# Row maxima written straight into the rows that are transposed, and both layer norms on ScalarE

**Profile.** The page is one execution under the profiler, slowest core; times in us unless marked ns, Lnnn a source line. Parts: engine busy times, 40 slices in busy tenths (PEclk is TensorE's granted clock), DMA queues, the critical chain, the costliest instruction groups (busy, mean ns, idle before and its releaser), DMA issues.

```text
span 167.4 us, 2694 instructions
## 1 busy us (share of the span) xinstructions
PE 133.9 (80%) x835; PEld 114.8 (69%) x835; DVE 121.7 (73%) x302; ACT 90.8 (54%) x204; POOL 100.8 (60%) x131
## 2 busy tenths in 40 slices
PE   4859649997878893669995798999999999998500
PEld 3634438665756772548994797999999999998400
DVE  5698885849799989744379589888768886777600
ACT  3138728484653521104966077667777778888000
POOL 7874989999082273657996420256446565660590
PEclk9999956999999998555699699999999999999975
DMA  4505999995000010001474899401000000004104
GB/s 138 121 16 105 258 339 333 343 338 180 2 0 0 0 36 32 32 32 48 105 176 97 298 419 417 184 28 39 27 28 25 28 25 4 0 2 136 56 0 127
DMA packets 19273, 19.15 MB, mean 114 GB/s; under 512 B 1953, under 2 KB 17100, under 8 KB 18618
## 3 DMA queue, kind: packets, MB, share of 16 engines
q1 hardware_dynamic: 16834, 11.57, 24.2%
q0 software_dynamic: 2048, 7.24, 12.3%
q10 hardware_dynamic: 376, 0.16, 0.3%
HBM read 7.82 MB, written 6.42 MB: 85 GB/s over the span
## 4 chain that ended last, share of the span: by engine, by line
PE 48%; DVE 24%; POOL 10%; issue 6%; DMA 4%; ACT 4%; POOLq 1%; DVEq 0%
PE bank L1238 16%; PE bank L1252 14%; PE bank L1025 4%; DVE sumT L770 4%; DVE nmax L754 3%; PE bank L1076 3%; DMA xnT<-y_slots 3%; POOL x_slots L492 2%; DVE x_mem L693 2%; DVE k_blk L960 2%; PE bank L1036 2%; DVE nm_cols L763 2%; PE bank L1219 2%; PE bank L1207 2%; PE bank L1061 1%
## 5 line engine op out<-in xcount | busy, mean ns | idle before, releaser
L526 POOL DMA_INDIRECT y_slots<-y_rows,probs_mem x26 | 25.6, 983 | 26.0 <-DVE y_rows L947 21.4
L960 DVE TENSOR_TENSOR k_blk<-bank,k_blk 128x512 fp32r<-128x512 f32 x42 | 28.7, 684 | 8.0 <-ACT k_blk L659 8.0
L654 ACT ACTIVATE bank<-bank,bias_cols 128x256 f32<-128x256 f32 x64 | 25.9, 446 | 15.5 <-PE bank L1238 15.1
L1252 PE MATMUL bank<-k_blk,w_hl 128*128 128x256 f32 x192 | 30.5, 297 | 4.2 <-DVE k_blk L960 3.9
L1252 PEld LDWEIGHTS bank<-k_blk,w_hl 128*128 128x128 f32 x192 | 25.6, 196 | 6.7 <-issue 5.5
L659 ACT CAST k_blk<-bank 128x512 fp32r<-128x512 f32 x42 | 25.1, 601 | 0.0
L479 POOL TENSOR_TENSOR w_hl<-w_raw,w_hl 128x512 fp32r<-128x512 f32 x16 | 20.0, 1272 | 0.0
L1238 PE MATMUL bank<-x_hi,w_hl 128*128 128x256 f32 x64 | 16.7, 328 | 0.0
L492 POOL DMA_INDIRECT x_slots<-x2n,place x12 | 11.8, 987 | 7.3 <-DVE place L826 4.4
L1076 PE MATMUL bank<-probs_mem,v_blk 128*128 128x256 f32 x64 | 15.5, 383 | 0.1
L1238 PE MATMUL bank<-xT_hi,w_hl 128*128 128x256 f32 x64 | 15.2, 300 | 0.0
(11 more groups left out here) (176 smaller groups left out, 304.8 us busy)
## 6 DMA issues: line engine op xcount, KB each, us to landing
w_raw<-in_L_ffn_W SPq DMA_DIRECT2D x16, 256.0 KB, 5.8
x_slots<-blank SPq DMA_DIRECT2D x1, 3300.0 KB, 16.1
q_st<-w_hl POOLq DMA_DIRECT2D x2, 1024.0 KB, 5.6
w_dyn<-w_hl POOLq DMA_DIRECT2D x2, 1024.0 KB, 7.7
probs_mem<-x_slots SPq DMA_DIRECT2D x13, 132.0 KB, 2.4
w_last<-w_hl POOLq DMA_DIRECT2D x1, 1024.0 KB, 8.9
x_mem<-in_x SPq DMA_DIRECT2D x2, 256.0 KB, 4.1
y_slots<-y_rows,probs_mem POOLq DMA_INDIRECT x26, 2.2
```

What stands on the lines that cost most here:

```text
L526: pool.indirect_dma_start(y_slots[:], bass.IndirectOffsetOnAxis(ap=x_in[:, n, s, P:P + 1].bitcast(U32), axis=0), y_rows[:, n % 4, s, :], N ...
L654: act.activation(bank[j % RING][:, cols], bank[j % RING][:, cols], ACT.Gelu_apprx_tanh, bias=b1_of(st, c0 + k)).then_inc(gelu_done, 1)
L960: dve.tensor_tensor(hid_lo[:, j % RING, :], bank[j % RING][:], hid_hi[:, j % RING, :].bitcast(F32), ALU.subtract).then_inc(lo_ready, 1)
L1252: ins = pe.matmul(bank[5 - st % 2][:, 0:BS], weights_of(st, a)[:, w], h[:, j % RING, k * BS:(k + 1) * BS], start=(c0 + k == 0 and m == 0), ...
```

**Timings so far.**

- median of 3 runs: 169.17 us (167.83 to 170.3)
- profiled execution: 169.31 us, span 167.4 us
- busy in the span: PE 133.9 us (80%), DVE 121.7 (73%), POOL 100.8 (60%), ACT 90.8 (54%)
- chain that ended last, by engine: PE 48%, DVE 24%, POOL 10%, issue 6%, DMA 4%, ACT 4%
- mean granted TensorE clock: 0.9 of full

**Reference program.**

```python
x = x + xattn(layernorm(x), ctx_1024, mask, Wq, bq, Wkv, bkv, Wo, bo)   # x (4, 256, 128), ctx (4, 64, 128), 16 heads
x = x + ffn(layernorm(x), Wg, bg, W1, b1, W2, b2)                       # 8 experts, top 2, hidden 512

def _layernorm(x, axis=-1, eps=1e-05):
    m = jnp.mean(x, axis=axis, keepdims=True)
    v = jnp.var(x, axis=axis, keepdims=True)
    return (x - m) / jnp.sqrt(v + eps)

# in xattn
attn = jnp.einsum('bhqd,bhkd->bhqk', Q, K) * scale
attn = jnp.where(key_padding_mask[:, None, None, :], -jnp.inf, attn)
attn = jax.nn.softmax(attn, axis=-1)
out = jnp.einsum('bhqk,bhkd->bhqd', attn, V)
# in ffn
gate_probs = jax.nn.softmax(x @ Wg + bg, axis=-1)
_, top_idx = jax.lax.top_k(gate_probs, k)
...
h = jax.nn.gelu(jnp.einsum('bsf,efh->bseh', x, W1) + b1)
expert_out = jnp.einsum('bseh,ehf->bsef', h, W2) + b2[None, None]
return jnp.einsum('bsef,bse->bsf', expert_out, selected)
```

**Modification.** The negated maxima are reduced directly into `nm_cols`, rounded, and the remainder is no longer formed, nor are the ones in the key rows that picked it up. The fill of `nm_cols` goes from GpSimd to VectorE, and most of the fill of `v_blk` from VectorE to GpSimd. Both layer norms go from VectorE to ScalarE, as an activation with a scale column (`rstd`) and a shift column (minus mean times `rstd`); GpSimd forms the shift with two more small instructions. In ScalarE's order the second norm of batch b - 2 stands ahead of the exponentials of batch b.

```diff
+        shift1 = sb("shift1", [P, T])
-        nmax = sb("nmax", [P, T, HEADS])
...
-            def rstd(mv, rs, lo, hi):
+            def rstd(mv, rs, shift, lo, hi):
                 link(pool.tensor_scalar(rs[:, lo:hi], mv[:, lo:hi, 1], EPS, 1.0, ALU.add, ALU.mult))
-                return pool.tensor_tensor(rs[:, lo:hi], rs[:, lo:hi], minus_half[:, lo:hi], ALU.pow)
+                link(pool.tensor_tensor(rs[:, lo:hi], rs[:, lo:hi], minus_half[:, lo:hi], ALU.pow))
+                link(pool.tensor_scalar(shift[:, lo:hi], mv[:, lo:hi, 0], -1.0, 1.0, ALU.mult, ALU.mult))
+                return pool.tensor_tensor(shift[:, lo:hi], shift[:, lo:hi], rs[:, lo:hi], ALU.mult)
...
             link(own_ones(1))
-            link(own_ones(1 + GH))
...
-            link(pool.memset(nm_cols[:].bitcast(F32), 0.0))
-            pool.memset(nm_cols[:, :, :, 0:1].bitcast(F32), 1.0).then_inc(fill_ready, 1)
-            pool.wait_ge(fill_ready, 1)
-            pool.memset(v_blk[:, BH:B, :], 0.0).then_inc(v_filled, 1)
+            pool.memset(v_blk[:, 1:B, :], 0.0).then_inc(v_filled, 1)
...
+            def first_norm(h):
+                act.wait_ge(rstd1_ready, h + 1)
+                for t in range(h * TH, (h + 1) * TH):
+                    act.activation(xn[:, t, :], x_sb[:, t, :], ACT.Identity, bias=shift1[:, t:t + 1],
+                                   scale=rstd1[:, t:t + 1]).then_inc(xn_ready, 1)
...
+            def second_norm(b):
+                act.wait_ge(rstd2_ready, b + 1)
+                for t in range(TB * b, TB * (b + 1)):
+                    act.activation(x2n[:, t, 0, 0:D] if b < RB else x2n_last[:, t - RT, :], x1[:, t, :], ACT.Identity,
+                                   bias=shift2[:, t:t + 1], scale=rstd2[:, t:t + 1]).then_inc(x2n_ready, 1)
...
             keys_hi(0)
+            first_norm(0)
             keys_hi(1)
             xnT_of(0)
...
             k_blocks(3)
+            first_norm(1)
             nm_rows(0)
             xnT_of(1)
             for b in range(B):
+                if b >= 2:
+                    second_norm(b - 2)
                 exps(b)
                 if b >= 2:
                     x2T_of(b - 2)
...
                 sums_of(b)
+            second_norm(2)
             x2T_of(B - 2)
+            second_norm(3)
...
-                    dve.tensor_reduce(nmax[:, TB * b + t, 8 * half:8 * half + 8],
-                                      bank[half][:].rearrange("p (a k) -> p a k", k=SK), AX.X, ALU.max,
+                    dve.tensor_reduce(nm_cols[:, TB * b + t, G // 2 * half:G // 2 * (half + 1), 1:1 + GH],
+                                      bank[half][:].rearrange("p (g j k) -> p g j k", g=G // 2, k=SK), AX.X, ALU.max,
                                       negate=True).then_inc(max_read, 1)
-            def max_parts(b):
...
-                link(dve.tensor_copy(nm_cols[:, t, :, 1:1 + GH], rows))
-                dve.tensor_tensor(nm_cols[:, t, :, 1 + GH:1 + 2 * GH], rows, nm_cols[:, t, :, 1:1 + GH].bitcast(F32),
-                                  ALU.subtract).then_inc(nm_ready, 1)
...
             for b in range(B):
                 if b + 1 < B:
                     maxima(b + 1, 0)
-                if 2 <= b < B - 1:
-                    second_norm(b - 2)
                 if b + 1 < B:
                     maxima(b + 1, 1)
-                    max_parts(b + 1)
...
             def max_rows(b):
-                pe.wait_ge(nm_ready, b + 1)
+                pe.wait_ge(max_read, 2 * TB * (b + 1))
```

More of the change, by code:

```diff
@@ L150, in build @@
         rstd2 = sb("rstd2", [P, T])
+        shift2 = sb("shift2", [P, T])
         x2n = sb("x2n", [P, RT, TOP, ROW])
@@ L230, in build @@
         q_done, q_hi, q_lo = sem("q_done"), sem("q_hi"), sem("q_lo")
-        s_done, max_read, nm_ready = sem("s_done"), sem("max_read"), sem("nm_ready")
+        s_done, max_read = sem("s_done"), sem("max_read")
         nmT_done, nmT_ready = sem("nmT_done"), sem("nmT_ready")
@@ L417, in _ @@
             link(own_ones(1))
-            link(own_ones(1 + GH))
             pool.wait_ge(var1, 1)
-            rstd(mv1, rstd1, 0, TH).then_inc(rstd1_ready, 1)
+            rstd(mv1, rstd1, shift1, 0, TH).then_inc(rstd1_ready, 1)
             pool.wait_ge(rstd1_ready, 1)
@@ L438, in _ @@
             pool.wait_ge(var1, 2)
-            rstd(mv1, rstd1, TH, T).then_inc(rstd1_ready, 1)
-            link(pool.memset(nm_cols[:].bitcast(F32), 0.0))
-            pool.memset(nm_cols[:, :, :, 0:1].bitcast(F32), 1.0).then_inc(fill_ready, 1)
-            pool.wait_ge(fill_ready, 1)
-            pool.memset(v_blk[:, BH:B, :], 0.0).then_inc(v_filled, 1)
+            rstd(mv1, rstd1, shift1, TH, T).then_inc(rstd1_ready, 1)
+            pool.memset(v_blk[:, 1:B, :], 0.0).then_inc(v_filled, 1)
             pool.wait_ge(v_cleared, 1)
@@ L483, in second_rstd @@
                 pool.wait_ge(var2, b + 1)
-                rstd(mv2, rstd2, TB * b, TB * (b + 1)).then_inc(rstd2_ready, 1)
+                rstd(mv2, rstd2, shift2, TB * b, TB * (b + 1)).then_inc(rstd2_ready, 1)
             def send(b):
@@ L690, in norm_stats @@
                 return ins
-            def normalise(dst, src, mv, rs, t):
-                return dve.tensor_scalar(dst[:, t, :], src[:, t, :], mv[:, t, 0:1], rs[:, t:t + 1],
-                                         ALU.subtract, ALU.mult)
             def first_stats(h):
@@ L698, in first_stats @@
                 norm_stats(x_sb, mv1, h * TH, (h + 1) * TH).then_inc(var1, 1)
[L700 to L705, removed]
+            dve.memset(nm_cols[:].bitcast(F32), 0.0).then_inc(fill_ready, 1)
+            dve.wait_ge(fill_ready, 1)
+            dve.memset(nm_cols[:, :, :, 0:1].bitcast(F32), 1.0).then_inc(fill_ready, 1)
+            dve.memset(v_blk[:, 0:1, :], 0.0).then_inc(v_cleared, 1)
             dve.wait_ge(index_ready, 6)
@@ L716, in _ @@
                             .to_broadcast([P, G, 3, 32])).then_inc(rep_ready, 1)
-            first_norm(0)
             dve.wait_ge(ld_wq, 16)
@@ L753, in maxima @@
                     dve.wait_ge(s_done, n + 1)
-                    dve.tensor_reduce(nmax[:, TB * b + t, 8 * half:8 * half + 8],
-                                      bank[half][:].rearrange("p (a k) -> p a k", k=SK), AX.X, ALU.max,
+                    dve.tensor_reduce(nm_cols[:, TB * b + t, G // 2 * half:G // 2 * (half + 1), 1:1 + GH],
+                                      bank[half][:].rearrange("p (g j k) -> p g j k", g=G // 2, k=SK), AX.X, ALU.max,
                                       negate=True).then_inc(max_read, 1)
-            def max_parts(b):
-                dve.wait_ge(max_read, 2 * TB * (b + 1))
-                t = slice(TB * b, TB * (b + 1))
-                rows = nmax[:, t, :].rearrange("p t (g j) -> p t g j", g=G)
-                link(dve.tensor_copy(nm_cols[:, t, :, 1:1 + GH], rows))
-                dve.tensor_tensor(nm_cols[:, t, :, 1 + GH:1 + 2 * GH], rows, nm_cols[:, t, :, 1:1 + GH].bitcast(F32),
-                                  ALU.subtract).then_inc(nm_ready, 1)
             def normed_values(b):
@@ L782, in residual @@
                 norm_stats(x1, mv2, TB * b, TB * (b + 1)).then_inc(var2, 1)
[L784 to L788, removed]
             def largest(b):
@@ L828, in _ @@
             q_lo_of(0, range(G))
+            dve.wait_ge(fill_ready, 2)
             for t in range(TB):
                 maxima(0, t)
-            dve.wait_ge(fill_ready, 1)
-            max_parts(0)
-            first_norm(1)
             dve.wait_ge(v_done, 1)
@@ L859, in _ @@
                     choose(0)
-                if b == B - 1:
-                    second_norm(b - 2)
                 if b >= 1:
@@ L868, in _ @@
             places(1)
-            second_norm(2)
             residual(3)
@@ L873, in _ @@
                             before[:, RT, :].unsqueeze(2).to_broadcast([P, E, PARTS])).then_inc(counts_ready, 1)
-            second_norm(3)
             places(2)
@@ L1141, in _ @@
                 scores(0, n)
-            pe.wait_ge(fill_ready, 1)
+            pe.wait_ge(fill_ready, 2)
             max_rows(0)
```

**Forecast.** Bound: the stages before 76.7 us, where TensorE waits in turn for VectorE, ScalarE and GpSimd. Attention ending 0.2 us later plus 0.5 us in the last chain made 0.7 us, less slack +0.5 us: 169.6 us, between 166.8 and 172.0.

**After the run.** New time over old: 1.0426, so slower.

The changed kernel takes 176.62 us (median of 4 runs, 175.4 to 179.09) against 168.96 us before (4 runs, 167.83 to 170.3): a ratio of 1.0426, 95% interval 1.0291 to 1.0562. It is slower. The ratio goes by the fast runs alone, so the slow run of 179.09 us is not in it and it is not the quotient of the two medians. The profiled execution took 175.53 us, its span is 173.7 us.

What follows compares the result with a forecast made beforehand.

Steps and rivals of the forecast that it cites:

- That feed-forward and start only shift with what lies before: Little moves at the start; the feed-forward begins once the last batch is normed and should only shift with it.
- The forecast of 11.0 us: At the start: ScalarE's four first norms, about 0.3 us each, end near 11.0 us; VectorE's ended at 10.96 us.
- 1.5 us gained by step 2: Loop over batches: 0.5 us from the maxima's split plus 1.0 us from cast and subtraction, gained as step 2 begins.
- 1.73 us cast: VectorE, step 1 of the loop: VectorE loses this cast; TensorE's own matmuls hide half of the saving.
- That the exponentials must wait for the norm in ScalarE's queue: Step 2: second norm of batch b - 2 precedes batch b's exponentials, which start 1.3 us later than before.
- That attention would end only 0.2 us later: End of attention: TensorE waits for exponentials in steps 2 and 3, giving back the gain; end 0.2 us later.
- 0.5 us for the shift in the last chain: Between GpSimd's power and the first feed-forward matmul: the last shift adds 0.5 us.
- The way to the faster side: ScalarE's wait mostly hidden, VectorE's savings reach the end, TensorE keeps its clock: about 165.5 us; over 2% faster: 0.12.

**Why the prediction was wrong.**

The forecast was 169.6 us, between 166.8 and 172.0, and the changed kernel took 176.62 us. The main cause is the place of the second layer norm in ScalarE's order. It stands ahead of exponentials whose input is ready, and it has to wait for statistics, for GpSimd's power and for the shift. TensorE then waits 3.4 us for the exponentials in step 2 and 2.7 us in step 3, and its granted clock falls to half (0.50, 1.2 GHz) behind each wait. With this norm alone moved, in the kernel before, the time was 176.63 us, on a chip where the kernel before took 170.08 us; there the whole change, but with the norm behind the exponentials, took 169.78 us.

- **That feed-forward and start only shift with what lies before** held. From the first feed-forward matmul to the end it is 90.8 us before and 90.95 us after; the first norms end at 11.11 us against 10.96 us. The forecast of 11.0 us had two errors in it that partly cancel: a ScalarE norm was put at 0.3 us (1.63 us were measured for four), and the first began at 9.48 us and not at 9.8 us.
- **1.5 us gained by step 2** was measured as 0.66 us in the profiled run (45.06 us before, 44.40 us after). In three variants with the same program up to there it was 1.1 to 2.3 us. The spread goes with TensorE's clock: between 24 and 32 us it was granted 0.54 on average in the changed kernel's profile, and 0.57, 0.63 and 0.72 in the three others, the higher the earlier; before it was 0.74. The 1.73 us cast that was counted as saved was also mostly no work: it ended when GpSimd's instructions ended, and with only the second norm moved the same cast, begun 1.5 us later, took 0.19 us. The term came out about right on average, in part by luck, with a spread of over 1 us that the prediction did not give it.
- **That the exponentials must wait for the norm in ScalarE's queue** was the right mechanism, and mis-sized. They were forecast 1.3 us later than before; the forecast's own terms give 1.7 us (47.70 less 1.5, plus 0.5 and 0.6, is 47.30 us, against 45.58 us). They came 2.8 us later (48.37 us). Of the further 1.1 us, 0.8 us is the smaller head start, and 0.2 us is ScalarE's norm, which held the exponentials back by 0.78 us and not 0.6 us. The Trainium skill, page "ScalarE: Activation LUTs", section "What ACT_TABLE_LOAD costs", has 186 ns plus 0.833 ns per element and about 93 ns for each scale or bias that is a column: 479 ns here by estimate, and the trace has 485 ns.
- **That attention would end only 0.2 us later** is the step that failed. The last residual of attention was added 5.3 us later (73.58 us against 68.26 us). The 0.2 us had no working behind it: the prediction took a delay of the exponentials for one that TensorE would mostly absorb, and in step 3 it did not carry the first delay on; the exponentials of step 3 came 4.7 us later than before (61.72 against 57.05 us). It also put nothing in the sum for TensorE's clock, which it named only on the faster side, for a TensorE that idles less and so keeps it. With idle transposes put into the two waits and the order left as it was, the time was 172.16 us; by its trace 4.1 us of the loss between step 2 and the feed-forward are the half clock and 3.6 us what the wait costs without it.
- **0.5 us for the shift in the last chain** came out as 0.8 us: from GpSimd's first instruction to the first feed-forward matmul 4.0 us before and 4.83 us after, of which 0.28 us is that two norms take longer on ScalarE (0.89 against 0.61 us).
- **The way to the faster side** was real, only not in this kernel. With the second norm put back on VectorE and all else kept, the time was 167.12 us against 170.08 us: the straight maxima, the moved fills and the first norm on ScalarE are together worth about 3 us by medians.

What stays open: how those 3 us divide between the maxima, the fills and the first norm, and why they do not show beside the second norm on ScalarE (that norm moved alone and the whole change both take 176.6 us). Open too is why, with the norm behind the exponentials, 2.4 of the 9.3 us that the feed-forward begins earlier are lost again. One VectorE instruction of 24x5 elements took 6.0 us there, but it took 5.9 us in the changed kernel too, where the later stages still took no longer than before.

**What to carry to other kernels.**

When work moves to an idle engine, ask where it stands in that engine's order and not how idle the engine is: an instruction with a late input, put ahead of ready work, delays all that is behind it by its input's lateness, here about 3 us twice for a pair of norms of 0.88 us. Put it behind the ready work and look whether anyone needs it sooner; here that took the loss away, and brought no gain over the kernel before (169.78 against 170.08 us). And where the engine that is then kept waiting is TensorE, price the wait with the clock behind it: here the half clock cost as much again as the wait. Before counting an instruction's time as saved, look whether it was working: the cast that the change removed stood still for most of its 1.73 us.

**What the runs showed of the hardware.**

- TensorE's clock fell to half (0.50) behind idle times of 3.4 and 2.7 us, and with idle transposes in those waits, which left it idle for 0.6 and 0.4 us, it stayed at 1.00. But it does not need a wait of 3 us. With the second norm back on VectorE it fell (0.51 on average between 48 and 50 us) behind idle times of 0.47 and 0.77 us; before, with waits of the same length at the same places, it stayed at 1.00.
- How long the clock stays at half early on differs between kernels with the same program up to there: between 24 and 32 us it was 0.54, 0.57, 0.63 and 0.72 on average in four of them, and they began step 2 at 44.40, 43.95, 42.89 and 42.77 us.
- A VectorE instruction on a few elements can stand still until GpSimd, working without a pause, has come to the end of its row of instructions. `passed` (24x5) took 5.86 to 6.27 us in four of the kernels, across six or seven GpSimd instructions, and ended within 0.05 us of the end of the last; it took 0.37 and 0.56 us in the two others, though GpSimd worked without a pause there too. The cast that the change removed (128x32) took 0.19, 0.95, 1.20 and 1.73 us in its four executions. The Trainium skill, page "SBUF — State Buffer", section "Who interferes with whom", says that some VectorE forms contend with GpSimd for a shared pair of ports, and that whichever issues first has it for its whole instruction. The ends of the long ones agree, since they fall on the end of a GpSimd instruction; that one waits through several in a row is more than the page says, and what decides whether it does stays open.
